# The second edge loop keeps the maximum found by each edge: weight and decay from one difference

## The edit

The scan of the maximum takes its operations in the other order, (state max score) plus mark, so that at each edge it holds the maximum of the edges before it, reset at a segment's first edge. One difference, score minus that maximum, then gives both factors: the weight is exp(-relu(-gap)), the decay exp(-relu(gap)). ScalarE makes the two Relus and the two exponentials; it writes the decay to a PSUM bank, one buffer, which both accumulating scans read. A one-column instruction on VectorE starts each chunk's scan. The cap by the mark and the second difference are gone. ScalarE's stage that makes the marks' tile now stands ahead of its copy of finished rows.

```diff
-            mx = [ring[:, k * CE:k * CE + CE + 1] for k in range(4)]
-            dd = [b[:, 0:CE] for b in spare[20:24]]
+            mx, below = ([ring[:, k * CE:k * CE + CE] for k in q] for q in ((0, 1), (2, 3)))
+            gap, above = ([b[:, 0:CE] for b in q] for q in (spare[20:22], spare[22:24]))
-            pK, pC, pV = (bank[i] for i in (0, 3, 4))
+            pK, pC, pV, pD = (bank[i] for i in (0, 3, 4, 7))
...
                 def starts(c, k):
                     after(act, i_mark, c)
-                    after(act, i_cap, c, 2)
+                    after(act, i_max, c, 2)
                     nc.scalar.activation(nb[c % 2], pC[:, 0:CE], ACT.Identity, scale=BIG, bias=epsc[:, 3:4]).then_inc(i_nb, 1)
 
+                def cut(c, k):
+                    after(act, i_gap, c)
+                    nc.scalar.activation(below[c % 2], gap[c % 2], ACT.Relu, scale=-1.0)
+                    nc.scalar.activation(above[c % 2], gap[c % 2], ACT.Relu).then_inc(i_cut, 1)
+
                 def exp(c, k):
-                    after(act, i_cap, c)
-                    nc.scalar.activation(ee[k], ee[k], ACT.Exp)
-                    nc.scalar.activation(dd[k], dd[k], ACT.Exp).then_inc(i_exp, 1)
+                    after(act, i_cut, c)
+                    after(act, i_sum, c, 4)
+                    nc.scalar.activation(ee[k], below[c % 2], ACT.Exp, scale=-1.0).then_inc(i_exp, 1)
+                    after(act, i_sum, c, 1)
+                    nc.scalar.activation(pD[:, 0:CE], above[c % 2], ACT.Exp, scale=-1.0).then_inc(i_decay, 1)
...
-                pipelined(act, ECH, [(3, exp), (4, inverses), (7, put), (1, starts)])
+                pipelined(act, ECH, [(3, cut), (3, exp), (4, inverses), (1, starts), (7, put)])
...
                 def scores(c, k):
                     after(pe, i_kq, c)
-                    after(pe, i_diff, c, 2)
+                    after(pe, i_gap, c, 2)
+                    after(pe, i_edge, c, 1)
                     nc.tensor.matmul(pS[c % 2][:, 0:CE], blk[:, :], kq[c % 2], start=True, stop=True).then_inc(i_s, 1)
...
-                def maximum(c, k):
-                    after(dve, i_s, c)
+                def first(c, k):
+                    s = c % 2
                     after(dve, i_nb, c)
                     after(dve, i_max, c, 1)
-                    if k == 0 and c > 0:
-                        nc.vector.tensor_copy(mx[0][:, 0:1], mx[3][:, CE:CE + 1])
-                    nc.vector.tensor_tensor_scan(mx[k][:, 1:CE + 1], nb[c % 2], pS[c % 2][:, 0:CE],
-                                                 mx[(k - 1) % 4][:, CE:CE + 1] if c else mx[0][:, 0:1], ALU.add, ALU.max).then_inc(i_max, 1)
-
-                def differences(c, k):
+                    if c == 0:
+                        nc.vector.tensor_copy(mx[s][:, 0:1], nb[s][:, 0:1]).then_inc(i_edge, 1)
+                    else:
+                        nc.vector.scalar_tensor_tensor(mx[s][:, 0:1], pS[1 - s][:, CE - 1:CE], mx[1 - s][:, CE - 1:CE],
+                                                       nb[s][:, 0:1], ALU.max, ALU.add).then_inc(i_edge, 1)
+
+                def maximum(c, k):
+                    s = c % 2
+                    after(dve, i_s, c)
+                    after(dve, i_edge, c)
+                    nc.vector.tensor_tensor_scan(mx[s][:, 1:CE], pS[s][:, 0:CE - 1], nb[s][:, 1:CE], mx[s][:, 0:1],
+                                                 ALU.max, ALU.add).then_inc(i_max, 1)
+
+                def gaps(c, k):
+                    s = c % 2
                     after(dve, i_max, c)
-                    nc.vector.tensor_tensor(dd[k], mx[k][:, 0:CE], mx[k][:, 1:CE + 1], ALU.subtract)
-                    nc.vector.tensor_tensor(ee[k], pS[c % 2][:, 0:CE], mx[k][:, 1:CE + 1], ALU.subtract).then_inc(i_diff, 1)
-
-                def cap(c, k):
-
-                    after(dve, i_diff, c)
-                    nc.vector.tensor_tensor(dd[k], dd[k], nb[c % 2], ALU.min).then_inc(i_cap, 1)
+                    after(dve, i_cut, c, 2)
+                    nc.vector.tensor_tensor(gap[s], pS[s][:, 0:CE], mx[s], ALU.subtract).then_inc(i_gap, 1)
...
@@ -1534,15 +1545,16 @@
                     s = c % 2
                     after(dve, i_sum, c, 1)
                     after(dve, i_log, c, 2)
-                    nc.vector.tensor_tensor_scan(ll[s], dd[k], ee[k], ll[1 - s][:, CE - 1:CE], ALU.mult, ALU.add)
+                    after(dve, i_decay, c)
+                    nc.vector.tensor_tensor_scan(ll[s], pD[:, 0:CE], ee[k], ll[1 - s][:, CE - 1:CE], ALU.mult, ALU.add)
                     after(dve, i_w, c)
-                    nc.vector.tensor_tensor_scan(oo[k], dd[k], wv[s], oo[(k - 1) % 4][:, CE - 1:CE],
+                    nc.vector.tensor_tensor_scan(oo[k], pD[:, 0:CE], wv[s], oo[(k - 1) % 4][:, CE - 1:CE],
                                                  ALU.mult, ALU.add).then_inc(i_sum, 1)
...
-                pipelined(dve, ECH, [(1, times), (2, maximum), (5, attend), (2, differences), (3, weigh), (2, cap),
+                pipelined(dve, ECH, [(2, first), (1, times), (2, maximum), (5, attend), (2, gaps), (3, weigh),
                                      (3, accumulate)])
```

More of the change, by code:

```diff
@@ L1397, in program @@
         i_q, i_x1, i_cont, i_scat = ([sem(f"i_{n}{k}") for k in range(4)] for n in ("q", "x1", "cont", "scat"))
-        i_k, i_kq, i_s, i_mark, i_nb, i_max, i_edge, i_diff, i_cap, i_exp = (
-            sem("i_" + n) for n in ("k", "kq", "s", "mark", "nb", "max", "edge", "diff", "cap", "exp"))
+        i_k, i_kq, i_s, i_mark, i_nb, i_edge, i_max, i_gap, i_cut, i_exp, i_decay = (
+            sem("i_" + n) for n in ("k", "kq", "s", "mark", "nb", "edge", "max", "gap", "cut", "exp", "decay"))
         i_v, i_w, i_sum, i_log, i_rec, i_attn, i_o, i_out, i_first = (
@@ L1494, in _ @@
             def _(dve):
-                nc.vector.memset(mx[0][:, 0:1], 0.0)
                 nc.vector.memset(ll[1], 0.0)
```

## The program it belongs to

```python
scores = jnp.einsum('ehd,ehd->eh', q[c], k[r]) / math.sqrt(HD)
smax = jax.ops.segment_max(scores, c, num_segments=n)
ex = jnp.exp(scores - smax[c])
ssum = jax.ops.segment_sum(ex, c, num_segments=n)
alpha = ex / (ssum[c] + EPS)
out = jax.ops.segment_sum(alpha[:, :, None] * v[r], c, num_segments=n)
out = out.reshape(n, D) @ Wo.T + bo
```

## Where the time went without the edit

| | before |
|---|---|
| median of 3 runs (lowest to highest), us | 2009.91 (2007.32 to 2011.87) |
| the profiled execution's own time, us | 2018.34 |
| its span, us | 2016.6 |
| VectorE busy over the span, us (share) | 1774.9 (88%) |
| ScalarE busy, us (share) | 1486.7 (74%) |
| TensorE busy, us (share) | 1532.9 (76%) |
| GpSimd busy, us (share) | 1336.8 (66%) |

### Its profile

One profiled execution on the slowest core, in us unless ns is written; L12 is line 12 of the kernel. 1 busy time (PEld: TensorE's weight loads), 2 busy tenths in 40 slices (PEclk: granted clock), 3 DMA queues, 4 the chain that ended last, 5 costly groups with the idle time before them and its releaser, 6 DMA issues. The chain is left out here.

```text
span 2016.6 us, 30375 instructions
## 1 busy us (share of the span) xinstructions
PE 1532.9 (76%) x7418; PEld 961.8 (48%) x7418; DVE 1774.9 (88%) x5331; ACT 1486.7 (74%) x3215; POOL 1336.8 (66%) x1010
## 2 busy tenths in 40 slices
PE   2888888832699996899999994777777677776762
PEld 1777777700465664555555552444444233333331
DVE  5999999789787873999999994999999599999990
ACT  2999999876455554999999993999999445554440
POOL 3766666468788852865555566888884048888887
PEclk9999999955799998999999997999999899999985
DMA  5999999589799974899999986788887334433421
GB/s 159 293 290 288 288 290 286 178 297 353 249 305 286 312 222 143 267 311 306 305 310 309 306 278 166 211 229 231 227 231 197 102 88 105 104 99 89 109 72 36
DMA packets 294162, 450.07 MB, mean 223 GB/s; under 512 B 83614, under 2 KB 197380, under 8 KB 287716
## 3 DMA queue, kind: packets, MB, share of 16 engines
q1 hardware_dynamic: 157490, 296.30, 48.2%
q10 hardware_dynamic: 56498, 89.70, 13.6%
q0 software_dynamic: 80000, 62.14, 12.9%
HBM read 244.71 MB, written 205.20 MB: 223 GB/s over the span
## 5 line engine op out<-in xcount | busy, mean ns | idle before, releaser
L1189 POOL DMA_INDIRECT out_rows<-gram,scai x200 | 313.7, 1569 | 160.8 <-ACT gram L1457 100.8
L434 POOL DMA_INDIRECT mean_d<-gram,scai x200 | 245.8, 1229 | 204.6 <-issue 103.2
L407 POOL DMA_INDIRECT bufs<-in_x,srci x200 | 242.2, 1211 | 138.8 <-issue 80.0
L1033 POOL DMA_INDIRECT gram<-mean_d,srci x200 | 272.6, 1363 | 75.5 <-issue 65.2
L1154 PE MATMUL bank<-bufs,w2s 128*128 128x512 f32 x392 | 216.2, 633 | 31.7 <-DVE bufs L1098 31.2
L614 PE MATMUL bank<-hn 128*128 128x129 f32 x1568 | 192.1, 281 | 55.8 <-ACT hn L579 53.1
L614 PEld LDWEIGHTS bank<-hn 128*128 128x128 f32 x1568 | 182.7, 195 | 67.2 <-ACT hn L579 64.3
L676 POOL DMA_INDIRECT xa<-in_x,dsti x104 | 135.6, 1304 | 59.9 <-issue 31.1
L676 POOL DMA_INDIRECT hn<-in_x,dsti x96 | 125.2, 1304 | 34.3 <-issue 33.1
L1161 PEld LDWEIGHTS bank<-ident,bufs 128*128 128x128 f32 x784 | 97.7, 141 | 104.5 <-issue 101.8
L1098 DVE SCALAR_TENSOR_TENSOR bufs<-bank,bn,bufs 128x512 f32<-128x512 f32 x196 | 143.9, 734 | 0.1
(11 more groups left out here) (259 smaller groups left out, 4395.8 us busy)
## 6 DMA issues: line engine op xcount, KB each, us to landing
mean_d<-xp ACTq DMA_DIRECT2D x25, 2000.0 KB
xa<-in_x SPq DMA_DIRECT2D x25, 1024.0 KB, 6.9
xa<-in_x SPq DMA_DIRECT2D x50, 512.0 KB, 6.4
xp<-in_x SPq DMA_DIRECT2D x24, 1024.0 KB, 7.1
xp<-in_x SPq DMA_DIRECT2D x48, 512.0 KB, 6.2
out_rows<-xa SPq DMA_DIRECT2D x48, 512.0 KB
out_rows<-xp SPq DMA_DIRECT2D x48, 512.0 KB
hs_d<-bufs SPq DMA_DIRECT2D x50, 250.0 KB
```

What stands on the lines that cost most here:

```text
L407: nc.gpsimd.indirect_dma_start(dest[k][:, t, :], None, table[:, :], bass.IndirectOffsetOnAxis(ap=index[:, col:col + 1], axis=0)).then_inc( ...
L434: nc.gpsimd.indirect_dma_start(mean_d[:, :], bass.IndirectOffsetOnAxis(ap=scai[:, col:col + 1], axis=0), mean_rows[c % 4][:, t, :], None, ...
L1033: nc.gpsimd.indirect_dma_start(mean_rows[c % HF][:, t, :], None, mean_d[:, :], bass.IndirectOffsetOnAxis(ap=srci[:, col:col + 1], axis=0)) ...
L1189: nc.gpsimd.indirect_dma_start(out[:, :], bass.IndirectOffsetOnAxis(ap=scai[:, col:col + 1], axis=0), rows[k][:, t, :], None, bounds_check ...
```

## Forecast, written ahead of the run

The prediction took GpSimd's scatters in the second edge loop as the bound, with VectorE only having to keep pace: 2010 - 68 (cheaper scatters) - 5 (shorter lag) = 1937 us, range 1922 to 1966.

## Timing with the edit

New time over old: 0.9591, so faster.

The median fell from 2010.89 to 1926.88 us (four runs each on the same chip, the three of the table above among those of the kernel before), a ratio of 0.9591, 95% interval 0.9563 to 0.962: 84 us faster. There is one trace of each kernel, so how far a loop's length varies from one execution to the next is not shown.

What follows compares the result with a forecast made beforehand.

Steps and rivals of the forecast that it cites:

- GpSimd sets the end: Second edge loop: GpSimd's 200 row scatters, 1.569 us each plus about 0.30 us of issue, about 374 us, set the end.
- its scatters wait for VectorE's instructions with two SBUF inputs: Second edge loop: a scatter starting while VectorE runs such an instruction waits for its end, 1.95 us instead of 1.19.
- 68 of the 73 us: Second edge loop: scatters that seldom wait any more save 68 us; the shorter lag before the first scatter saves 5.
- VectorE as a mere condition: Second edge loop: VectorE must only keep pace, its 7.1 us a chunk falling to about 6.05, close to GpSimd's 6.1.
- the 1.53 us forecast with their issue: Second edge loop: with few collisions each GpSimd scatter needs about 1.53 us including issue, 306 us in all.
- 306 us of scatters instead of 374: Second edge loop: GpSimd's 200 scatters with their issue fall from about 374 to 306 us, 68 us less.
- 5 us from the shorter lag: Start of the second edge loop: the lag of seven chunks before the first scatter shortens by about 5 us.
- The other side: Second edge loop: waits for the decay's single PSUM buffer make VectorE's pitch 7.7 us, about 2035 us; slower given 0.06.

## Review

### Why the prediction was right, and where it was wrong

The time is 1926.88 us; the forecast was 1937 us, range 1922 to 1966. **The main cause** is in two parts that add up; each is told by the length of the loop, from VectorE's first instruction in it to the end of the last scatter. VectorE's turn, its instructions for one chunk, became 7.09 - 6.04 = 1.05 us shorter, because two of its operations and their time went: with the whole change but the decay left in SBUF, the loop went from 418.8 to 366.6 us, 52.2 us less. And the scatters on GpSimd nearly stopped waiting for VectorE, because the scans read the decay from PSUM: with that alone, on the old list of operations, the loop went to 393.3 us, 25.5 us less. Both together gave 340.8 us, 78.0 us less, and 52.2 + 25.5 = 77.7. Leaving out the cap and a difference also cheapened the scatters (1.569 to 1.332 us), but the 52 us are VectorE's: where the scatters were cheap on both sides (1.19 us), the shorter list took the loop from 393.3 to 340.8 us. These are lengths from one trace each; by the medians on one chip, against 2002.93 us of the kernel before, the two parts were 50.2 and 26.0 us.

- *GpSimd sets the end, and its scatters wait for VectorE's instructions with two SBUF inputs.* The wait is as forecast. Each of the 75 scatters of over 1.3 us in the trace of the kernel before ended 0.99 to 1.09 us after the end of such an instruction, sometimes only after the second or third in an unbroken row, up to 3.77 us; the mean fell from 1.569 to 1.194 us, and it rose to 1.332 us when only the decay went back to SBUF. With ScalarE's output left there and one scan's other input moved to PSUM it was 1.213 us. The Trainium skill (SBUF — State Buffer, section "Who interferes with whom") has a rule for this: a VectorE instruction with two SBUF inputs contends with a GpSimd instruction that reads SBUF, and one with at most one such input, outside the 2-port modes, does not. The trace agrees, 1.19 us where a scatter starts in a scan with a PSUM input half a microsecond before its end, against 1.59 to 2.76 us with 0.6 us left where that scan has two SBUF inputs; which of the scatter's accesses is held up no run here shows.
- *The step that failed: that this wait carries 68 of the 73 us, with VectorE as a mere condition.* On the old list with cheap scatters (1.193 us) the loop shortened by 25.5 us only, as VectorE's turn stayed at 7.09 us and GpSimd began to wait for finished rows. About 52 us belong to VectorE's list. The prediction read GpSimd's continuous work as the bound; but VectorE was almost without idle time as well, and GpSimd's scatters had been stretched to VectorE's turn: in a turn of the kernel before without a long wait the four took 1.94, 1.19, 1.21 and 1.52 us, which with 0.30 us each of issue is 7.06 us, against VectorE's 7.09. That the sum came out near all the same is luck: four scatters at the 1.53 us forecast with their issue are 6.1 us, close to VectorE's new turn (6.05 us forecast, 6.04 measured), which the prediction had only as a check that VectorE keeps pace.
- *306 us of scatters instead of 374, and 5 us from the shorter lag.* From the first scatter's start to the last one's end it was 302.2 us instead of 374.9, and the first scatter came 38.6 us after the loop's start instead of 43.9. That is 72.7 + 5.3 us.
- *The other side, that the decay's single buffer holds up VectorE.* ScalarE waits 47.5 us in all for that buffer, about 1 us a chunk, but the decay is ready before VectorE comes to its scans; VectorE's groups show 0.1 us of idle time and less, but for 0.9 us before the last multiply, which waits for another of ScalarE's outputs. The path did not bind.
- The rest of the distance: the medians differ by 84 us and the loops in the two traces by 78. The 6 us between lie within the interval (0.9563 to 0.962 of 2010.89 us is 76 to 88 us) and are not put down to anything.

After the change VectorE sets the loop: with one more difference of 0.59 us a turn, the scatters nearly as cheap (1.218 us), the loop took 29.3 us more.

### What to carry to other kernels

When two engines are both without gaps, one of them may be stretched to the other's pitch: compare one instruction's price in the steady state with its price where the other engine is done (here 1.57 and 1.19 us), and list which instruction ran when the slow ones started. Where GpSimd issues indirect transfers beside VectorE, give each long VectorE instruction a PSUM operand, if a bank is free; moving one of a scan's two inputs is enough. Then count the turn of the engine that remains: it, and not the freed engine, says what the next operation taken away is worth (here 50 us for each us of VectorE's turn).

### What the runs showed of the hardware that was not expected

- A scatter can wait through several VectorE instructions with two SBUF inputs that stand back to back, but does not always: of 41 that started at the same place of the cap in the kernel before, 10 waited through it and both scans (3.77 us), 10 through it and one scan (2.6 us), and 21 came in right behind the cap (1.5 us). What decides is not shown.
- A scatter that starts within about 0.2 us of such an instruction's end loses next to nothing by it: in the kernel before four that started 0.19 to 0.21 us before the end of the cap took 1.25 to 1.27 us.
- The loss is not proportional to VectorE's busy time with two SBUF inputs, as the scatters fall into step with VectorE's turn. In the kernel before 18 of the 20 scatters of over 2.5 us lie between 1709 and 1852 us; with the decay back in SBUF there were 12 such long scatters, bunched between 1761 and 1831 us; and with the decay in PSUM on the old list the cap and the difference, though they still have two SBUF inputs, held up almost none (mean 1.193 us).
- A scan whose input comes from PSUM costs the same as one from SBUF: the accumulating scans had means of 1.22 to 1.26 us in every run, on either side.
